# Token tiles stationary, weights moving, in every product of the accumulating bank

## The chip, the cores and the metric

The kernel runs on one core of one Trainium2 chip. The metric is the device time of one execution in microseconds (us). Before the change it is 1341.89 us, the median of three runs (1336.09 to 1342.46).

## The reference

A two-layer network runs over 8 sequences of 512 tokens with 128 features, in float32. In each layer the normalized input goes through an attention and an expert network side by side, and both results are added to the residual:

```
x  = L0_attn_x                                   # (8, 512, 128)
xn = layernorm(x)
x  = x + L0_attn(rmsnorm(xn)) + L0_ffn(xn)       # windowed attention of 64 tokens, 16 heads; 8 gated experts, weighted by a router
xn = layernorm(x)
x  = x + L1_attn(xn) + L1_ffn(xn)                # causal attention with rotary embedding, 16 heads; 8 GELU experts, the best one chosen
```

The last step of each branch is a product with a weight matrix of 128 output features: `w_out` of the attention (eight 128x128 pieces in layer 0, one in layer 1), `Wd` and `W2` of the eight experts, and the bias `b2` chosen by the router. These are the products that the change touches. All of a layer's are summed into the same 512 x 128 result of one sequence.

## The kernel before

The kernel is written by hand, engine by engine, with semaphores. A loop over the 8 batches (sequences) holds in each turn the whole of both layers for one sequence. Tokens are kept in four tiles of 128 (NT = 4), either as rows (128 tokens on the partitions, `x`, `xn`, `hn`) or turned (128 features on the partitions, 512 tokens free, `xT`, `glc`, `oT`, `act`, `ocT`).

PSUM has eight banks. Seven rotate: `claims()` lists every job in TensorE's order with the semaphore that releases its bank, and `bank_plan()` gives each job the bank that was claimed longest ago; a claim is a wait of TensorE on the semaphore of the job that held the bank before. The eighth, `ysum`, accumulates the output of a layer. Each product into it has the weights as the stationary operand (loaded into the array, 128x128) and the 512 turned tokens as the moving one, so `ysum` holds the sum turned: features on the partitions. A float32 product is executed by TensorE as two passes, each a weight load and a matmul; the trace shows every product as x2.

Per batch these products are, in TensorE's order: `down0(e)` (L621) for eight experts and `out0(a, c)` (L631) for eight pairs of heads in layer 0; the bias (L745), `down1(e)` (L626) for eight experts and the product with `wo1` (L840) in layer 1: 26 in all.

At the end of each layer the sum is copied by ScalarE from `ysum` into `yT`, which is half of `act` (L922 and L968), turned back by TensorE with four transposes into a rotating bank (jobs y0, L719, and y1, L843; the transposes have line L510), and added to the residual by VectorE: `x1` at L1344, `yout` at L1437. After L1344 VectorE computes the moments (L1071, L1074), POOL the scales, and VectorE the normalized `xn1` (in `hn`, L1081), whose four tiles TensorE transposes (job x1T, L510); ScalarE copies it out (L851), and the router, the values (L734) and the rotary products follow.

TensorE executes strictly in the written order. Work of the next batch is laid into the gaps by hand: two of its eight query products (`queries`, three passes each, L501 to L503) go ahead of the eighth `down0`, the other six behind the y0 turn. At the end of a batch the order is: the transposes of `ocT`, two value products of the next batch, the product with `wo1`, the transposes of the router weights (`turn_weights`), y1, and then the next batch's `pm_scores` (L667, L668) and `scores` (L676, L680). The scores need rows of maxima that SP writes to DRAM and reads back (L420, L422). SP stores the output and loads the next residual (`x`) and the input after it (`xin`) once `out_ready` has come.

`down0(0)` waits for `y1_copied` of the batch before, and the tanh of expert 0 for `y1_turned`, because both share storage with the turn. The shared copy of ScalarE (L851) and the shared transpose (L510) serve many jobs, so the rows below tell them by their tiles.

Of the kernel before, what the change touches and what calls it, by code (L numbers as in the profile page):

```python
# [12 lines left out]
ALU = mybir.AluOpType  # L13
# [3 lines left out]
P = 128  # L17
BATCH = 8
S = 512
NT = S // P  # L20
# [6 lines left out]
CH = HH // 2  # L27
NE = 8
# [22 lines left out]
def sized_jobs(widths, order):  # L51
# [26 lines left out]
    "y0_copied": 1, "y0_turned": 1, "x1_ready": 1,  # L78
# [6 lines left out]
    "out1_added": 1, "hidden_made": 8, "gelu_made": 8, "down1_added": 8, "y1_copied": 1, "y1_turned": 1,  # L85
# [31 lines left out]
def claims():  # L117
# [4 lines left out]
    def add(b, job, sem, n):  # L122
        out.append(((b, job), sem, b * PER[sem] + START.get(sem, 0) + n))

# [34 lines left out]
    for b in range(BATCH):  # L159
# [24 lines left out]
        add(b, "y0", "x1_ready", 1)  # L184
# [38 lines left out]
        add(b, "y1", "out_ready", 1)  # L223
# [21 lines left out]
START = {"stored": 1, "y1_turned": 1, "y1_copied": 1}  # L245
# [3 lines left out]
def build(nc, ins, out):  # L249
    plan = PLAN  # L250
    with ExitStack() as ctx:
# [3 lines left out]
        sem = {name: ctx.enter_context(nc.semaphore(name)) for name in PER}  # L255
# [8 lines left out]
        ysum = banks[:, NB, :]  # L264

        def bank(b, job):
            return banks[:, plan[b, job][0], :]
# [12 lines left out]
        wo0 = sb("wo0", [P, H // 2, P], F32)  # L280
# [46 lines left out]
        x1 = x  # L327
# [29 lines left out]
        yT = act[:, 0, :]  # L357
# [122 lines left out]
        def _(pe):  # L480
# [24 lines left out]
            def turn(o, src, wait, dt=F32):  # L505

                o = o if dt == F32 else o.bitcast(BF16)
                for t in range(NT):
                    wait(t)
                    mm = pe.transpose(o[:, P * t:P * (t + 1)], src(t), (ident if dt == F32 else identb[:, :]))  # L510
                return mm


            def turn_h(up, claim):
                turn(claim("hT"), lambda t: hn[:, t, :], lambda t: pe.wait_ge(sem["h_ready"], up("h_ready", t + 1)))\
                    .then_inc(sem["hT_made"], 1)
# [85 lines left out]
            for b in range(BATCH):  # L602
# [13 lines left out]
                def down0(e):  # L616
                    pe.wait_ge(sem["glu_c"], up("glu_c", e + 1))
                    if e == 0:

                        pe.wait_ge(sem["y1_copied"], up("y1_copied", 0))  # L620
                    pe.matmul(ysum, wd[:, e, :], glc[:, e % 2, :], start=(e == 0), stop=(e == NE - 1),  # L621
                              skip_group_check=True).then_inc(sem["down0_added"], 1)

                def down1(e):
                    pe.wait_ge(sem["gelu_made"], up("gelu_made", e + 1))
                    pe.matmul(ysum, w2[:, e, :], act[:, e % 2, :], start=False, stop=False, skip_group_check=True)\  # L626
                        .then_inc(sem["down1_added"], 1)

                def out0(a, c):
                    pe.wait_ge(sem["oT_made"], up("oT_made", CH * a + c + 1))  # L630
                    pe.matmul(ysum, wo0[:, CH * a + c, :], oT[:, c % 2, :], start=False, stop=False,  # L631
                              skip_group_check=True).then_inc(sem["out0_added"], 1)
# [28 lines left out]
                for a in range(2):  # L661
# [54 lines left out]
                    if a and more:  # L716
                        queries(up_next, claim_next, 0, range(Q_FIRST))
                    down0(4 * a + 3)
                turn(claim("y0"), lambda t: yT[:, P * t:P * (t + 1)],  # L719
                     lambda t: pe.wait_ge(sem["y0_copied"], up("y0_copied", 1)) if t == 0 else None).then_inc(sem["y0_turned"], 1)  # L720
# [23 lines left out]
                pe.wait_ge(sem["y0_copied"], up("y0_copied", 1))  # L744
                pe.matmul(ysum, b2[:, :], ohT, start=True, stop=False, skip_group_check=True)  # L745
# [94 lines left out]
                pe.matmul(ysum, wo1, ocT, start=False, stop=True, skip_group_check=True).then_inc(sem["out1_added"], 1)  # L840
                if more:
                    turn_weights(up_next, claim_next)
                turn(claim("y1"), lambda t: yT[:, P * t:P * (t + 1)],  # L843
                     lambda t: pe.wait_ge(sem["y1_copied"], up("y1_copied", 1)) if t == 0 else None).then_inc(sem["y1_turned"], 1)
# [3 lines left out]
        def _(scalar):  # L848
            def copy(up, dst, src, made, n, done):
                scalar.wait_ge(sem[made], up(made, n))  # L850
                scalar.activation(dst, src, ACT.Copy).then_inc(sem[done], 1)  # L851
# [26 lines left out]
            for b in range(BATCH):  # L878
                up, up_next, more = upto(b), upto(b + 1), b + 1 < BATCH

                def tanh0(e):
                    scalar.wait_ge(sem["gate_made"], up("gate_made", e + 1))
                    if e >= 2:
                        scalar.wait_ge(sem["glu_a"], up("glu_a", e - 1))
                    if e == 0:

                        scalar.wait_ge(sem["y1_turned"], up("y1_turned", 0))
                    scalar.activation(act[:, e % 2, :], bank(b, ("gate", e)), ACT.Tanh, scale=0.5).then_inc(sem["tanh_made"], 1)  # L888
# [33 lines left out]
                copy(up, yT, ysum, "down0_added", NE, "y0_copied")  # L922
# [45 lines left out]
                copy(up, yT, ysum, "out1_added", 1, "y1_copied")  # L968
# [89 lines left out]
        def _(dve):  # L1058
# [226 lines left out]
            for b in range(BATCH):  # L1285
# [56 lines left out]
                dve.wait_ge(sem["y0_turned"], up("y0_turned", 1))  # L1342
                dve.wait_ge(sem["residual_loaded"], up("residual_loaded", 16))
                dve.tensor_tensor(x1[:, :, :], x[:, :, :], bank(b, "y0").rearrange("p (t d) -> p t d", t=NT), ALU.add)\  # L1344
# [91 lines left out]
                dve.wait_ge(sem["y1_turned"], up("y1_turned", 1))  # L1436
                dve.tensor_tensor(yout[:, :, :], x1[:, :, :], bank(b, "y1").rearrange("p (t d) -> p t d", t=NT), ALU.add)\  # L1437
# [86 lines left out]
```

## Time and profile before

| | us |
|---|---|
| median of three runs | 1341.89 (1336.09 to 1342.46) |
| the profiled execution | 1339.7 |
| its span | 1338.0 |
| granted TensorE clock, mean | 0.974 |

The profile is of one execution. Its span is the time from the first to the last instruction of the core; the profiled execution is 1.7 us longer. The granted clock is a share of 2.4 GHz and takes two values here, 1.00 and 0.50. Times in rows are in us from the start of the span unless marked ns.

### The profile page before, as it was taken

The numbers are of one execution on the slowest core, as the hardware profiler recorded it, in microseconds if no ns is written. First come the engines' busy times: TensorE is split into PE (matmuls) and PEld (weight loads), VectorE is DVE, ScalarE is ACT, GpSimd is POOL, SyncE is SP. The second block draws the span as 40 slices with busy tenths as digits, with TensorE's granted clock in tenths as the row PEclk, the third lists the DMA queues.
The fourth block names the chain that finished last, engine by engine and source line by source line (L and its number), as shares of the span: only waits on it lengthen the run. The fifth ranks groups of instructions, "written<-read, shape, count | busy, mean of one in ns | idle before, by whom it ended". The sixth has DMA issues, their size and how long they took to land.

```text
span 1338.0 us, 24287 instructions
## 1 busy us (share of the span) xinstructions
PE 1165.2 (87%) x9488; PEld 698.8 (52%) x9488; DVE 846.5 (63%) x1895; ACT 556.9 (42%) x1001; POOL 303.3 (23%) x599
## 2 busy tenths in 40 slices
PE   2589988999889998899889998899988998889877
PEld 2456544656445654556446554465644565455543
DVE  7854686647854587545865478564775459754563
ACT  0243336333554336533364334633355432653135
POOL 6121014220250104310142202412034110421013
PEclk9889999999999999999999999999999999999898
DMA  6000120003000030000300012000300003000030
GB/s 240 17 1 3 41 56 16 13 1 83 15 26 2 1 84 14 26 2 24 73 3 25 2 61 37 26 3 1 83 15 26 2 1 84 14 18 2 28 69 10
DMA packets 34625, 41.82 MB, mean 31 GB/s; under 512 B 3560, under 2 KB 29296, under 8 KB 34480
## 3 DMA queue, kind: packets, MB, share of 16 engines
q1 hardware_dynamic: 34512, 40.27, 11.3%
q8 instruction: 76, 1.25, 0.4%
q14 instruction: 37, 0.30, 0.1%
HBM read 25.06 MB, written 15.20 MB: 30 GB/s over the span
## 4 chain that ended last, share of the span: by engine, by line
PE 56%; DVE 25%; DMA 7%; ACT 5%; issue 3%; POOL 2%; SPq 1%; POOLq 0%; DVEq 0%; ACTq 0%
DMA KS<-scratch 5%; PE banks L501 5%; PE banks L502 5%; PE banks L503 5%; PE banks L657 4%; PE banks L621 4%; DVE mx L1398 4%; PE banks L510 4%; PE banks L775 3%; PE banks L631 3%; PE banks L803 3%; PE banks L787 3%; PE banks L680 3%; PE banks L696 2%; POOL big L1032 2%
## 5 line engine op out<-in xcount | busy, mean ns | idle before, releaser
L1398 DVE TENSOR_REDUCE mx<-banks 128x1 f32<-128x384 f32 (+3 forms) x352 | 204.1, 631 | 46.5 <-PE banks L775 44.7
L958 ACT ACTIVATE big<-banks 128x512 f32<-128x512 f32 (+1 forms) x352 | 176.9, 560 | 121.6 <-PE banks L787 119.0
L1050 POOL TENSOR_SCALAR_AFFINE_SELECT big<-big 128x128 f32<-128x128 f32 (+2 forms) x352 | 123.0, 350 | 447.1 <-ACT big L958 437.2
L851 ACT ACTIVATE big<-banks 128x512 f32<-128x512 f32 x192 | 113.9, 599 | 126.8 <-PE banks L503 113.2
L1032 POOL TENSOR_SCALAR_AFFINE_SELECT big<-big 64x512 f32<-64x512 f32 x128 | 83.9, 655 | 344.3 <-ACT big L904 329.5
L775 PE MATMUL banks<-KS,QS 96*128 96x384 bf16 (+3 forms) x512 | 117.4, 300 | 0.0
L787 PE MATMUL banks<-QS,KS 98*128 98x256 bf16 (+3 forms) x512 | 113.1, 300 | 3.8 <-DMA QS<-mrows 3.8
L1293 DVE SCALAR_TENSOR_TENSOR glu<-act,banks 128x512 f32<-128x512 f32 x64 | 43.9, 686 | 108.8 <-ACT act L888 107.2
L803 PE MATMUL banks<-big 128*32 128x512 f32 (+3 forms) x1024 | 95.5, 445 | 13.4 <-POOL big L1050 13.1
L939 ACT ACTIVATE act<-banks,small 128x512 f32<-128x512 f32 x64 | 44.0, 688 | 142.2 <-PE banks L503 142.2
L1308 DVE TENSOR_TENSOR oT<-banks,spread 128x512 f32<-128x512 f32 x64 | 44.3, 692 | 91.9 <-PE banks L631 62.7
L888 ACT ACTIVATE act<-banks 128x512 f32<-128x512 f32 x64 | 38.3, 599 | 147.3 <-PE banks L503 147.1
L904 ACT ACTIVATE big<-banks 64x512 f32<-64x512 f32 x128 | 75.9, 593 | 14.0 <-PE banks L680 11.2
L621 PE MATMUL banks<-glc,wd 128*128 128x512 f32 x128 | 70.3, 631 | 6.5 <-DVE glc L1300 6.5
L772 PE MATMUL banks<-mask,identb 128*128 128x128 bf16 x384 | 74.4, 221 | 0.0
L501 PE MATMUL banks<-hTs,aq 128*128 128x512 f32 x128 | 56.0, 438 | 15.2 <-DVE gpm L1264 15.2
L626 PE MATMUL banks<-act,w 128*128 128x512 f32 x128 | 66.8, 603 | 0.0
L680 PE MATMUL banks<-big,hT 128*64 128x512 f32 x256 | 65.9, 594 | 0.0
L787 PEld LDWEIGHTS banks<-QS,KS 98*128 98x128 bf16 x512 | 44.9, 99 | 39.5 <-issue 13.4
L1122 DVE CAST big<-big 128x512 f16<-128x512 f32 x128 | 50.2, 425 | 21.1 <-ACT big L851 20.9
L631 PE MATMUL banks<-oT,wo 128*128 128x512 f32 x128 | 61.8, 605 | 0.4
L657 PEld LDWEIGHTS banks<-big 128*64 128x64 f32 x1024 | 55.6, 137 | 12.1 <-issue 12.1
(237 smaller groups left out, 2287.8 us busy)
## 6 DMA issues: line engine op xcount, KB each, us to landing
scratch<-big SPq DMA_DIRECT2D x16, 384.0 KB, 2.6
QS<-scratch SPq DMA_DIRECT2D x32, 192.0 KB, 3.8
KS<-scratch SPq DMA_DIRECT2D x32, 192.0 KB, 5.1
scratch<-big SPq DMA_DIRECT2D x16, 256.0 KB, 2.2
xin<-in_x SPq DMA_DIRECT2D x8, 256.0 KB, 3.5
x<-in_x SPq DMA_DIRECT2D x8, 256.0 KB, 3.2
scratch<-big SPq DMA_DIRECT2D x16, 128.0 KB, 1.8
out<-hn SPq DMA_DIRECT2D x8, 256.0 KB, 2.5
```

The costliest lines, as they stand in the source:

```text
L501: pe.matmul(o, w[0], m[0], start=first, stop=False, skip_group_check=True)
L621: pe.matmul(ysum, wd[:, e, :], glc[:, e % 2, :], start=(e == 0), stop=(e == NE - 1), skip_group_check=True).then_inc(sem["down0_added"], 1)
L657: mm = pe.matmul(o[DH0 * r:DH0 * (r + 1), P * t:P * (t + 1)], v[:, t, DH0 * h:DH0 * (h + 1)], PT[:, t, h, :], start=False, stop=True, skip ...
L680: mm = pe.matmul(o[SEG * w:SEG * (w + 1), :].rearrange("p (h q) -> p h q", h=HH), hT[:, k:k + SEG], q32[:, :, k:k + SEG], start=False, sto ...
L775: mm = pe.matmul(o[:, w * j:w * (j + 1)], QS[0:MROW, g % LOADED, h0 + j, P * t:P * (t + 1)], KS[0:MROW, g % LOADED, h0 + j, 0:w], start=Fa ...
L787: mm = pe.matmul(o[:, w * j:w * (j + 1)], KS[0:MROW + 2, g % LOADED, h0 + j, P * i:P * (i + 1)], QS[0:MROW + 2, g % LOADED, h0 + j, P * i: ...
L803: mm = pe.matmul(o[32 * h:32 * h + 32, P * i:S], v1[:, i, GH * g + h, :], ring[:, (NEJ * g + n) % RING, w * (h - h0):w * (h - h0 + 1)], st ...
L851: scalar.activation(dst, src, ACT.Copy).then_inc(sem[done], 1)
L958: scalar.activation(ring[:, m % RING, 0:w * k], bank(b, ("scores1", m))[:, 0:w * k], ACT.Exp)\
L1032: pool.affine_select(out=block_, in_=block_, compare_op=ALU.is_ge, fill=0.0, base=0, pattern=[[0, HH], [1, SEG]], channel_multiplier=-1).t ...
L1050: pool.affine_select(out=block_, in_=block_, compare_op=ALU.is_ge, fill=0.0, base=0, pattern=[[0, k], [1, P]], channel_multiplier=-1).then ...
L1398: dve.reduce_max(mx1[:, 0, t, h0:h0 + k], bank(b, ("rough1", slot))[:, 0:w * k].rearrange("p (h k) -> p h k", h=k), AX)\
```

## The change

Every product into `ysum` is done tile by tile: 128 tokens are the stationary operand, the weights (128 columns) the moving one, and the result of token tile t goes to columns 128t to 128t + 127 of the bank. `ysum` then holds the sum with tokens on the partitions, as `x` is laid out. A product is four calls of 128 columns in place of one of 512. ScalarE's two copies, the jobs y0 and y1 with their transposes, and their four semaphores go; VectorE adds the residual directly from `ysum`. `down0(0)` now waits for `out_ready` of the batch before (VectorE's addition has read the bank), and the bias of layer 1 for `x1_ready`. The tanh of expert 0 no longer waits for the turn.

```diff
@@ claims() @@
-        add(b, "y0", "x1_ready", 1)
...
-        add(b, "y1", "out_ready", 1)
...
-START = {"stored": 1, "y1_turned": 1, "y1_copied": 1}
+START = {"stored": 1}
...
-        yT = act[:, 0, :]
@@ TensorE @@
+            def add_product(tokens, w, first, last):
+                for t in range(NT):
+                    mm = pe.matmul(ysum[:, P * t:P * (t + 1)], tokens[:, P * t:P * (t + 1)], w, start=(first and t == 0), stop=last,
+                                   skip_group_check=True)
+                return mm
...
                 def down0(e):
                     pe.wait_ge(sem["glu_c"], up("glu_c", e + 1))
-                    if e == 0:
-                        pe.wait_ge(sem["y1_copied"], up("y1_copied", 0))
-                    pe.matmul(ysum, wd[:, e, :], glc[:, e % 2, :], start=(e == 0), stop=(e == NE - 1),
-                              skip_group_check=True).then_inc(sem["down0_added"], 1)
+                    if e == 0 and b:
+                        pe.wait_ge(sem["out_ready"], up("out_ready", 0))
+                    add_product(glc[:, e % 2, :], wd[:, e, :], e == 0, e == NE - 1).then_inc(sem["down0_added"], 1)
                 def down1(e):
-                    pe.matmul(ysum, w2[:, e, :], act[:, e % 2, :], start=False, stop=False, skip_group_check=True)\
-                        .then_inc(sem["down1_added"], 1)
+                    add_product(act[:, e % 2, :], w2[:, e, :], False, False).then_inc(sem["down1_added"], 1)
                 def out0(a, c):
-                    pe.matmul(ysum, wo0[:, CH * a + c, :], oT[:, c % 2, :], start=False, stop=False,
-                              skip_group_check=True).then_inc(sem["out0_added"], 1)
+                    add_product(oT[:, c % 2, :], wo0[:, CH * a + c, :], False, False).then_inc(sem["out0_added"], 1)
...
-                turn(claim("y0"), lambda t: yT[:, P * t:P * (t + 1)],
-                     lambda t: pe.wait_ge(sem["y0_copied"], up("y0_copied", 1)) if t == 0 else None).then_inc(sem["y0_turned"], 1)
...
-                pe.wait_ge(sem["y0_copied"], up("y0_copied", 1))
-                pe.matmul(ysum, b2[:, :], ohT, start=True, stop=False, skip_group_check=True)
+                pe.wait_ge(sem["x1_ready"], up("x1_ready", 1))
+                add_product(ohT, b2[:, :], True, False)
...
-                pe.matmul(ysum, wo1, ocT, start=False, stop=True, skip_group_check=True).then_inc(sem["out1_added"], 1)
+                add_product(ocT, wo1, False, True).then_inc(sem["out1_added"], 1)
                 if more:
                     turn_weights(up_next, claim_next)
-                turn(claim("y1"), lambda t: yT[:, P * t:P * (t + 1)],
-                     lambda t: pe.wait_ge(sem["y1_copied"], up("y1_copied", 1)) if t == 0 else None).then_inc(sem["y1_turned"], 1)
@@ ScalarE @@
-                    if e == 0:
-                        scalar.wait_ge(sem["y1_turned"], up("y1_turned", 0))
...
-                copy(up, yT, ysum, "down0_added", NE, "y0_copied")
...
-                copy(up, yT, ysum, "out1_added", 1, "y1_copied")
@@ VectorE @@
-                dve.wait_ge(sem["y0_turned"], up("y0_turned", 1))
+                dve.wait_ge(sem["down0_added"], up("down0_added", NE))
                 dve.wait_ge(sem["residual_loaded"], up("residual_loaded", 16))
-                dve.tensor_tensor(x1[:, :, :], x[:, :, :], bank(b, "y0").rearrange("p (t d) -> p t d", t=NT), ALU.add)\
+                dve.tensor_tensor(x1[:, :, :], x[:, :, :], ysum.rearrange("p (t d) -> p t d", t=NT), ALU.add)\
                     .then_inc(sem["x1_ready"], 1)
...
-                dve.wait_ge(sem["y1_turned"], up("y1_turned", 1))
-                dve.tensor_tensor(yout[:, :, :], x1[:, :, :], bank(b, "y1").rearrange("p (t d) -> p t d", t=NT), ALU.add)\
+                dve.wait_ge(sem["out1_added"], up("out1_added", 1))
+                dve.tensor_tensor(yout[:, :, :], x1[:, :, :], ysum.rearrange("p (t d) -> p t d", t=NT), ALU.add)\
                     .then_inc(sem["out_ready"], 1)
```

## Rows read from the trace of the kernel before

**Rows 1.** The page: busy us (share of the span) and instructions of each engine.
```profile
PE 1165.2 (87%) x9488; PEld 698.8 (52%) x9488; DVE 846.5 (63%) x1895; ACT 556.9 (42%) x1001; POOL 303.3 (23%) x599
```

**Rows 2.** The page: shares of the chain that ended last, by engine.
```profile
PE 56%; DVE 25%; DMA 7%; ACT 5%; issue 3%; POOL 2%; SPq 1%; POOLq 0%; DVEq 0%; ACTq 0%
```

**Rows 3.** Chain of waits, middle of the third batch: start us, us, what.
```profile
457.73 1.14 PE banks L621 x2
...
458.89 0.61 ACT act L851
...
459.63 0.63 PE banks L510 x4
```

**Rows 4.** Timeline, same place: start us, us, engine, line, operation, [idle before <-releaser].
```profile
460.02 0.48 PE L501 MATMUL banks<-hTs,aq 128*128 128x512 f32 x1
460.30 0.69 DVE L1344 TENSOR_TENSOR x<-x,banks 128x512 f32<-128x512 f32 x1 [2.62 <-PE banks L510]
...
463.80 1.12 DVE L1081 TENSOR_SCALAR hn<-x,mv,sc 128x128 f32<-128x128 f32 x4 [1.49 <-POOL sc L980]
...
464.31 0.99 PE L510 MATMUL banks<-small,hn 128*128 128x128 f32 x4
```

**Rows 5.** Chain of waits: a transfer of maxima, a batch's end, the kernel's end.
```profile
184.51 1.50 DMA QS<-mrows
...
543.18 0.61 ACT act L851
...
1332.67 0.61 ACT act L851
...
1334.54 0.69 DVE hn L1437
```

**Rows 6.** Timeline, end of the third batch and start of the fourth.
```profile
542.07 0.22 SPq L422 DMA_DIRECT2D QS<-mrows  x1
542.12 1.02 PE L840 MATMUL banks<-spread,small 128*128 128x512 f32 x2
542.98 0.39 PE L510 MATMUL banks<-identb,wpx 128*128 128x128 bf16 x4
...
543.41 0.41 DVE L1221 COPY wT<-banks 24x512 bf16<-24x512 bf16 x1 [2.84 <-PE banks L510]
...
544.39 0.38 PE L667 MATMUL banks<-gmT,selpm 128*128 128x512 bf16 x1
544.59 0.69 DVE L1437 TENSOR_TENSOR hn<-x,banks 128x512 f32<-128x512 f32 x1 [0.77 <-PE banks L510]
...
545.56 0.41 PE L676 MATMUL banks<-QS,neg 98*64 98x512 bf16 x2
...
552.51 0.69 DVE L1293 SCALAR_TENSOR_TENSOR glu<-act,banks 128x512 f32<-128x512 f32 x1 [1.29 <-ACT act L888]
```

**Rows 7.** Chain of waits: a product of the bank, and L734.
```profile
419.43 0.86 PE banks L621 x2
...
467.10 1.87 PE banks L734 x8
```

**Rows 8.** Line L621: durations min/median/max in ns, first and last start in us, form.
```profile
L621 PEld LDWEIGHTS banks<-glc,wd x128: 186/188/191, 84.2 to 1247.2; 128*128 128x128 f32 x128
L621 PE MATMUL banks<-glc,wd x128: 591/593/697, 84.2 to 1247.6; 128*128 128x512 f32 x128
```

**Rows 9.** Timeline, second batch: the weight loads of L730.
```profile
308.81 0.97 PEld L730 LDWEIGHTS banks<-small,xT 128*128 128x128 f32 x8 [0.94 <-ACT big L851]
```

**Rows 10.** Windows: PE, PEld, DVE, ACT, POOL busy (x), PEclk, DMA, GB/s.
```profile
308.80:309.78 0.98, 0.94 (x9) 0.97 (x9) 0.94 (x2) 0.00 (x0) 0.00 (x0) 1.00 0.00 0
467.08:468.80 1.72, 1.72 (x10) 1.72 (x10) 1.18 (x7) 0.00 (x0) 0.00 (x0) 0.50 0.00 0
699.12:702.53 3.41, 3.41 (x9) 2.41 (x8) 0.00 (x0) 1.72 (x3) 0.00 (x0) 0.50 0.03 10
```

**Rows 11.** Window of L734 alone, first batch: PE busy (x), PEld busy (x), PEclk.
```profile
152.54:152.98 0.44, 0.39 (x3) 0.42 (x4) 1.00 0.14 37
```

More of the change, by code:

```diff
@@ L77 @@
     "glu_a": 8, "glu_b": 8, "glu_c": 8, "down0_added": 8,
-    "y0_copied": 1, "y0_turned": 1, "x1_ready": 1,
+    "x1_ready": 1,
     "stats1": 4, "moments1": 4, "scales1": 2, "xn1_ready": 4, "x1T_made": 1, "x1T_copied": 1, "splits1": 2,
@@ L84 @@
     "values1_made": NT * NG, "pv1_copied": NG // 2, "o1_turned": NG // 2, "o1_ready": NG, "ocT_made": 1, "ocT_copied": 1,
-    "out1_added": 1, "hidden_made": 8, "gelu_made": 8, "down1_added": 8, "y1_copied": 1, "y1_turned": 1,
+    "out1_added": 1, "hidden_made": 8, "gelu_made": 8, "down1_added": 8,
     "out_ready": 1, "stored": 16,
```

## The prediction

> **What bounds the kernel now.** I read the page first, the totals and then the chain that ended last. TensorE is busy 87% of the span, and no other engine over 63% [rows 1]. The chain gives TensorE 56%, VectorE 25%, and 5% to ScalarE [rows 2]. So it is neither one full engine nor free time everywhere: a chain that is mostly TensorE in program order, with short passages through other engines. Two questions follow. What do the products cost in the new form, and what are the passages worth in which the bank's sum is copied and turned?
>
> For the passages I read the chain of one middle batch (the third, 386 to 543 us) and the timeline around them. In the chain, after the last `down0` ends (457.73 + 1.14 = 458.87), come ScalarE's copy (0.61), 0.13 until TensorE has seen it, and four transposes (0.63) before anything else moves [rows 3]. The same sequence stands behind the product of `wo1` at the end of the batch: the copy at 543.18 [rows 5], four transposes, and only then the next batch's first matmul, L667 at 544.39 [rows 6]. The reader is to see that TensorE waits there on a copy of its own result.
>
> **The change, part by part.** The sum is made against the profiled execution, 1339.7 us (span 1338.0 and 1.7 around it). It lies 2.2 under the median of the runs, 1341.9, within their spread of 1336.1 to 1342.5.
>
> *1. The handover in the middle of a batch (y0), 8 times.* Before: product ends 458.87, VectorE's addition starts 460.30 [rows 4]. After: VectorE waits for the product itself. The reader of a finished product in the trace starts 0.02 us after it on ScalarE (458.89 [rows 3]); I allow VectorE 0.05. The product ends 0.04 later than now (part 3), so the addition starts at 458.96 and not 460.30: 1.34 us. Is something else late then? Three things meet at the transposes of `x1T` (L510 on `hn`, 464.31). VectorE's normalization moves the whole 1.34, since everything between is its own chain and POOL's two small steps. TensorE has six query products (18 matmuls) to do first; they start 460.02 [rows 4], and would start where the product leaves the array. A matmul of L621 lasts 0.593 [rows 8], but two take 0.86, 0.43 each [rows 7], so the array is free 0.16 ahead of the end of 458.87; with the 0.04 more that is 458.75, 1.27 earlier. ScalarE's copies of the queries follow TensorE at its pace and lose a copy of 0.60 ahead of them. The fourth transpose waits for the fourth tile of `hn`, not for queries (the transposes begin at 464.31, the tile is ready at 463.80 + 1.12 = 464.92 [rows 4]), so VectorE's 1.34 decides if TensorE follows, and I take 1.3. In the last batch there are no queries, and VectorE's part counts alone: 1.3 as well. Sum: 8 x 1.3 = 10.4. Behind it the chain runs through VectorE's rope and the loads from `scratch` at fixed distances; nothing there has a date of its own (SP issues each transfer when its semaphore comes), so the gain is kept. Bounds: nothing at all if a fixed date lay behind, 1.43 (458.87 to 460.30) at the most.
>
> *2. The handover at the end of a batch (y1), 7 times, and once at the end.* Now TensorE works on `wo1` from 542.12, turns the weights at 542.98, waits for the copy, turns y1 and starts L667 at 544.39 [rows 6]. After: the four bf16 transposes of the weights take their 0.22 (their share between 542.98 and the end of issue; they are 0.219 long and follow each other at 0.057, L510 on `wpx`: 0.39 for four [rows 6]), then L667. So L667 starts at 542.98 + 0.04 + 0.22 = 543.24 in place of 544.39: 1.15. What could be late next: the maxima rows for `scores` (L676), whose last transfer is issued at 542.07 [rows 6]; such a transfer took 1.50 in the chain at 184.51 [rows 5], so it lands at 543.6, and L676 would start at 545.56 - 1.15 = 544.4. It has 0.8 to spare. ScalarE is free (its copy goes), POOL's zeroing is over, and the bank of `pm_scores` and those behind it were released longer ago, since two claims fewer stand in the rotation. VectorE's addition of the output now follows `copy_weights` (starts 543.41, 0.41 long) instead of the turned y1 at 544.59, 0.7 earlier; the loads behind it on SP (store, `x`, `xin`) move with it, and VectorE's first work in the next batch, the moments of `xin`, waits for them. It is followed by 1.29 of idle time ahead of L1293, ended by ScalarE [rows 6]; it loses 0.4 of that (1.15 less 0.7) and stays hidden. 7 x 1.15 = 8.0. At the very end nothing fills: from 1332.67, the copy, to 1334.54, the addition, is 1.87 [rows 5], of which 0.05 stays: 1.8.
>
> The new waits cost nothing where they stand. `down0(0)` now waits for `out_ready` of the batch before, done at 544.59 + 0.69 = 545.28 [rows 6], and itself comes behind L1293 and two more steps, after 552.51 [rows 6]. The product of `b2` waits for `x1_ready`, which TensorE's own transposes of `x1T` have long needed.
>
> *3. The products.* There are 26 per batch (8 `down0`, 8 `out0`, 8 `down1`, `b2`, `wo1`). Today each is two pairs of weight load and matmul over 512 columns: on the chain 0.86 when TensorE runs through (L621 at 419.43 [rows 7]), with the drain behind it where another engine waits 1.14 [rows 3]. In the new form it is eight pairs, 128x128 f32 loaded and 128 columns moved. The same form is in the kernel: L734, `xT` loaded and `wv1` moved, 8 pairs for four tiles. Most of it runs at half the clock: 1.87 for eight on the chain [rows 7] at a granted 0.50 (1.2 GHz) [rows 10]. In the first batch its beginning is at 2.4 GHz: four loads in 0.42 us there, clock 1.00 [rows 11]; and L730, the same loads with 8 columns moved, does eight in 0.97 [rows 9], also at 1.00 [rows 10]: with 0.19 for one load (L621's, the same form [rows 8]) they are (0.97 - 0.19) / 7 = 0.111 apart. I take 0.112. Loads and matmuls therefore overlap, and the pair costs what the load costs: 8 x 0.112 = 0.90 for 0.86, 0.04 more. Bounds: nothing (0.86, if both pass at array pace), and 0.157 per pair = 1.26 per product if they go like the four f32 transposes with their drain (0.63 / 4 [rows 3]). I take 0.04, since L734 is the form itself. On the chain of the batch I count 16 of the 26: seven of L621, six of L631, two of L626 and that of L840; the others, such as the six `down1` while the loads from `scratch` run, are hidden. Two of the 16 are already in parts 1 and 2. 14 x 0.04 x 8 = 4.5 us lost.
>
> The Trainium skill (TensorE: Matmul & The Clock Gate, section Back-to-back issue gap) speaks against this: it says a real stream of load and matmul pairs at 128 columns sustains about 81 ns per matmul where the isolated gap is 56, that is 1.45 times. Laid on the 0.112 here as an estimate from that page it gives 1.30 us a product and 56 us more in all, a slower kernel. By that rule the trace does not agree: the four loads of L734 at full clock and the 0.111 of L730 [rows 9, 11] show no such stretch.
>
> *4. The clock.* It falls to 0.50 for short stretches: around L734 in the third batch, and in a batch's tail at 699 us [rows 10]. Ahead of L734 TensorE had only short transposes and the 8-column products. A stretch around L734 costs the chain about 1.0 (1.87 [rows 7] for 0.90). With 0.8 us of idle time less ahead of the queries they may become rarer; with everything moved they may fall elsewhere. I put 0 and keep -8 (8 x 1.0, all gone) and +13 (8 more of 3.4 us, the length of the one at 699, in TensorE's own passages, 1.7 each) as ends.
>
> Sum: -10.4 - 8.0 - 1.8 + 4.5 = -15.7 us. 1339.7 - 15.7 = 1324.0 from the profiled execution, 1326.2 from the median; I say 1325.
>
> **The rivals.**
> A. *The short pairs don't overlap.* Loads of tokens are not hidden behind 128 columns: at the 0.157 of the transposes [rows 3], 0.40 more for each of the 16 x 8 = 128 products on the chain, +51; less the 20 of the handovers, 1341.9 + 31 = 1373. If load and matmul alternated in full, at the 1.87 that L734 shows at half clock, +129 and 1451. It decides from 20.2 / 128 = 0.16 more per product, 0.127 per pair in place of 0.112. For it: the eightfold pairs come in longer rows than L734's. Against it: L734 and L730 [rows 9, 11]. The rule of the Trainium skill weighed above goes this way.
> B. *One handover is hidden.* Another wait takes over at the end of a batch, the maxima rows or the copies of the weights, and the 8.0 fall away: 1333. For it: the transfer is only 0.8 from being the last. Against: that 0.8.
> C. *The clock takes it back.* One more stretch at 1.2 GHz per batch, +13: 1338, no change. Against: there is less idle time, not more.
> D. *The clock gives more.* The stretches around L734 go: 1317.
>
> **How the numbers follow.** Forecast 0.70, with a range of its own of 1318 to 1332; A 0.08; B 0.09; C 0.07; D 0.06. Half a per cent (6.7 us) is about what a measurement of this kernel can tell from no change. Faster by more than that: the forecast, B, D and a little of C, 0.86; within it: most of C and the mildest of A, 0.07; slower: A, 0.07. The range leaves out A and part of C: 1313 to 1337.
>
> **What would show it.** Right: L1344 starts 0.05 to 0.1 after the last matmul of the eighth `down0`; L667 follows the transposes of the weights at once; no ScalarE copy to `act` in the chain; loads of the new products 0.11 apart at clock 1.00; VectorE's idle time before L1344 about 1.3 shorter; successive batches about 2 us closer. Wrong: products on the chain of 1.0 us and more, a wait in front of L676 for the rows, or more slices with a low granted clock. The prediction fails as a whole if a product takes over 1.02 us.

## The result and the profile after

The changed kernel takes 1325.05 us (median of four, 1322.88 to 1327.68) against 1341.39 for the kernel before in the same rounds: a ratio of 0.9887, 95% interval 0.9852 to 0.9921, 16.3 us less. Measured again, it took 1323.39 against 1340.74 (0.9877, 0.9860 to 0.9895). The forecast was 1325 in 1313 to 1337. Its profiled span is 1321.6, 16.4 less than before.

The page of the changed kernel: busy time by engine, then the chain that ended last.

```profile
PE 1154.0 (87%) x10585; PEld 813.6 (62%) x10672; DVE 846.2 (64%) x1895; ACT 548.5 (42%) x985; POOL 303.3 (23%) x599
...
PE 59%; DVE 26%; ACT 4%; DMA 4%; issue 4%; POOL 2%; SPq 0%; POOLq 0%; DVEq 0%; ACTq 0%
```

Against [rows 1, 2]: the weight loads grew from 698.8 to 813.6 us, since every product now loads eight times, and the time of TensorE's matmuls did not grow. ScalarE lost 16 instructions, the copies. The chain still belongs to TensorE and VectorE. An engine's share of the span tells nothing of the gain; the places do.

The middle of the third batch, the chain of waits of the changed kernel (start us, us, what), for [rows 3]:

```profile
457.49 0.70 DVE glc L1291
458.18 0.04 issue
458.23 1.16 PE banks L514 x8
459.39 0.23 PE banks L498
```

The eighth `down0` is now L514 (the shared line of all products), eight pairs in 1.16 where two took 1.14. Behind it no copy and no transposes stand, but the first query product of the next batch. The timeline of the same place, for [rows 4]:

```profile
459.42 0.69 DVE L1335 TENSOR_TENSOR x<-x,banks 128x512 f32<-128x512 f32 x1 [1.25 <-PE banks L514]
...
462.92 1.12 DVE L1072 TENSOR_SCALAR hn<-x,mv,sc 128x128 f32<-128x128 f32 x4 [1.48 <-POOL sc L971]
...
463.43 0.98 PE L507 MATMUL banks<-small,hn 128*128 128x128 f32 x4
```

From the first matmul of the product to VectorE's addition it is 1.19 us (458.23 to 459.42); before it was 2.57 (457.73 to 460.30). From the addition to the normalized tiles it is 3.50 in both, so the 1.38 arrives whole at the transposes of `x1T`.

The end of the same batch, timeline of the changed kernel, for [rows 6]:

```profile
540.63 0.22 SPq L419 DMA_DIRECT2D QS<-mrows  x1
540.70 1.05 PE L514 MATMUL banks<-small,spread 128*128 128x128 f32 x8
...
541.59 0.39 PE L507 MATMUL banks<-identb,wpx 128*128 128x128 bf16 x4
542.01 0.41 DVE L1212 COPY wT<-banks 24x512 bf16<-24x512 bf16 x1 [2.88 <-PE banks L507]
542.03 1.02 PE L668 MATMUL banks<-hT,gpm 128*128 128x512 f32 x2
542.35 0.67 DVE L1428 TENSOR_TENSOR hn<-x,banks 128x512 f32<-128x512 f32 x1
542.98 0.11 PEld L676 LDWEIGHTS banks<-QS,neg 98*64 98x64 bf16 x2 [0.76 <-DMA QS<-mrows]
542.98 0.41 PE L676 MATMUL banks<-QS,neg 98*64 98x512 bf16 x2
```

The weight load of L676 in the kernel before:

```profile
545.55 0.11 PEld L676 LDWEIGHTS banks<-QS,neg 98*64 98x64 bf16 x2 [0.76 <-issue]
```

From the product with `wo1` to L676 it is 2.28 (540.70 to 542.98), before 3.44 (542.12 to 545.56): 1.16 less. The record of L667 is missing in this batch. The rows of maxima are now the last thing that L676 was waiting for, but they don't delay it: its weight load stands idle for 0.76 in both kernels, and L676 starts 0.95 behind L668 in both. The margin is thin, though. The transfer issued at 540.63 landed at 542.61 by the trace's semaphore records, 0.37 ahead of L676. And the end of the kernel, chain of waits, for [rows 5]:

```profile
1316.02 2.09 PE banks L514 x8
1318.11 0.02 issue
1318.13 0.69 DVE hn L1428
```

From the end of the product to the addition it is 0.02 us, in place of the copy and the transposes. This product runs at 1.2 GHz and takes 2.09, exactly what it took in its old form there.

**Where the 16.4 went.** I cut both spans at the starts of the same instructions in each batch and added up:

| stretch, summed over the batches | before | after | |
|---|---|---|---|
| start to the first L696 (the sums of the denominators) | 82.3 | 84.0 | +1.6 |
| L696 of the first half to L696 of the second (8 products) | 324.4 | 325.9 | +1.5 |
| from there to the addition `x1` (8 products, handover) | 181.5 | 171.6 | -9.9 |
| `x1` to the first rough scores of layer 1 | 222.4 | 217.8 | -4.6 |
| these to the last product of the values | 377.0 | 376.9 | 0.0 |
| from there to the next batch's first L696 (7 times) | 138.8 | 135.6 | -3.1 |
| the same to the end of the kernel | 11.5 | 9.6 | -1.9 |

The batches' own values sit on a few levels. The second to last line is 19.4 or 20.9 before, and 18.24 or 19.83 after. The levels are those of the clock: windows of the changed kernel over the tails of four batches (PE, PEld, DVE, ACT, POOL busy, then PEclk):

```profile
226.90:230.20 3.30, 3.30 (x11) 2.72 (x12) 0.20 (x1) 1.19 (x2) 0.00 (x0) 0.50 0.04 10
383.90:387.20 3.30, 3.30 (x13) 2.90 (x12) 0.00 (x0) 1.52 (x3) 0.00 (x0) 0.50 0.06 15
694.60:697.90 3.30, 3.15 (x15) 3.03 (x15) 0.11 (x1) 1.10 (x2) 0.00 (x0) 0.50 0.04 10
...
1162.20:1165.50 3.30, 3.30 (x13) 2.89 (x12) 0.00 (x0) 1.50 (x3) 0.00 (x0) 0.50 0.04 10
```

The reader is to see the granted 0.50. I call such a piece of time a slow stretch. Before, the first seven batches each had one at L734 and two had one in the tail, which is what lies between the last product of the values and the next batch's first L696. After, two have it at L734's place or just behind it and five in the tail, where it costs more: 19.84 less 18.24, 1.6 us a piece. In the tails 4.9 is missing (7 x 1.15 = 8.05 expected, 3.1 seen), and that is the three more slow tails at 1.6. From the router product of layer 1 (L730) to the first rough scores the first seven batches took 152.8 together and now take 149.1, 3.7 less for five slow stretches less, about 0.7 each; the other 0.8 or 0.9 of the 4.6 came in the last batch. The two shifts nearly cancel. (Lines of the table are rounded each by itself.)

### The profile page after: what moved, and what is told of

It is laid out like the page before. It is cut to its first block, busy times and chain, and to the rows that moved or that the text cites. A ratio compares the mean times of both kernels' runs of the same rounds, so it can differ in the third digit from the quotient of the medians.

```text
span 1321.6 us, 26525 instructions
## 1 busy us (share of the span) xinstructions
PE 1154.0 (87%) x10585; PEld 813.6 (62%) x10672; DVE 846.2 (64%) x1895; ACT 548.5 (42%) x985; POOL 303.3 (23%) x599
## 4 chain that ended last, share of the span: by engine, by line
PE 59%; DVE 26%; ACT 4%; DMA 4%; issue 4%; POOL 2%; SPq 0%; POOLq 0%; DVEq 0%; ACTq 0%
PE banks L514 11%; PE banks L498 6%; DVE mx L1389 5%; PE banks L499 5%; PE banks L500 5%; PE banks L657 4%; PE banks L773 4%; PE banks L801 4%; PE banks L507 3%; PE banks L785 3%; PE banks L680 3%; DMA KS<-scratch 2%; PE banks L696 2%; POOL big L1023 2%; ACT big L897 2%
## 5 line engine op out<-in xcount | busy, mean ns | idle before, releaser
L514 PE MATMUL banks<-wd,glc 128*128 128x128 f32 x512 | 72.3, 284 | 6.4 <-DVE glc L1291 6.4
L514 PEld LDWEIGHTS banks<-wd,glc 128*128 128x128 f32 x512 | 63.3, 191 | 18.3 <-DVE glc L1291 12.4
L514 PEld LDWEIGHTS banks<-w,act 128*128 128x128 f32 x512 | 66.6, 192 | 6.8 <-ACT act L931 2.3
L514 PE MATMUL banks<-w,act 128*128 128x128 f32 x512 | 68.5, 277 | 0.0
L498 PE MATMUL banks<-hTs,aq 128*128 128x512 f32 x128 | 53.8, 420 | 15.2 <-DVE gpm L1255 15.2
```

The lines of the kernel that those rows point to most:

```text
L498: pe.matmul(o, w[0], m[0], start=first, stop=False, skip_group_check=True)
L514: mm = pe.matmul(ysum[:, P * t:P * (t + 1)], tokens[:, P * t:P * (t + 1)], w, start=(first and t == 0), stop=last, skip_group_check=True)
```

## Experiments

### Each half of the change by itself

`form_only` has the new products and the old handovers:

```diff
 # the kernel before, with add_product() as in the change
-pe.matmul(ysum, wd[:, e, :], glc[:, e % 2, :], start=(e == 0), stop=(e == NE - 1), ...)
+add_product(glc[:, e % 2, :], wd[:, e, :], e == 0, e == NE - 1)      # the other four likewise; copies and turns stay
```

> The kernel before with all 26 products per batch in the new form (token tiles stationary, weights moving), and both handovers left as they were: copy, four transposes, addition. The sum is turned once too often, so the output has another layout. My theory (a pair of load and matmul costs 0.111 us, a product 0.89 for 0.86, 16 of 26 on the chain): 0.03 to 0.04 x 128 = 4 to 5 us slower than before, about 1345.5. Rival, pairs that don't overlap or spread out (1.0 us and more a product): 18 us or more slower, and then the handovers must be worth 35. Rival, the form is free: no difference, and the handovers are worth 16 and not 20.

Measured: 1345.75, ratio 1.0029 (1.0011 to 1.0047), 3.9 us slower. The new form costs what the pair price says. In the trace each of the two parts of a batch that hold eight products is 0.18 us longer in every full batch (40.61 to 40.79, 22.86 to 23.04), so 0.023 a product.

`hand_only` has the old products and the new handovers:

```diff
 def add_product(tokens, w, first, last):
-    for t in range(NT):
-        mm = pe.matmul(ysum[:, P * t:P * (t + 1)], tokens[:, P * t:P * (t + 1)], w, ...)
-    return mm
+    return pe.matmul(ysum, w, tokens, start=first, stop=last, skip_group_check=True)
```

> The changed kernel with every product back in one call of 512 columns, weights stationary; VectorE still adds the residual straight from the bank, so tokens and features are mixed up in the output. My theory: the handovers alone, 8 x 1.38 + 7 x 1.15 + 1.8 = 21 less, about 1320, which is 4 to 5 under the changed kernel. Rival, the form is free: as fast as the changed kernel, 1325. If this and form_only do not add up to the whole (-16.3), the two parts act on each other.

Measured: 1322.85, ratio 0.9855 (0.9835 to 0.9876), 19.1 faster than before. With form_only's +3.9 that makes -15.2 for the measured -16.3: the parts add up within the intervals. VectorE's wait ahead of `x1` shows the first handover alone. Each row tells who waits, for whom, us in total, times, and the longest. The waits of the kernel before:

```profile
DVE x L1344 <- PE banks L510: 21.0, 8, 2.6
```

Of form_only:

```profile
DVE x L1348 <- PE banks L510: 21.3, 8, 2.7
```

Of hand_only:

```profile
DVE x L1332 <- PE banks L513: 9.8, 8, 1.2
```

And of the changed kernel:

```profile
DVE x L1335 <- PE banks L514: 10.0, 8, 1.3
```

The first difference, 21.0 to 10.0, is 1.38 a batch; the form adds 0.2 to 0.3 in eight.

### One handover at a time

`direct_mid` keeps the copy and the turn at the end of a batch, `direct_end` those in the middle; both have the new products.

> Products in the new form, the sum of layer 0 added straight from the bank, the sum of layer 1 still copied, transposed and added (so its part is turned once too often in the output). My theory: form_only less 8 x 1.38 = 11 us: about 1334.5. Rival, that the gain in the middle is hidden by the query products of the next batch: little under form_only. Steps in the trace: x1 added 1.3 us earlier after the eighth down0; a batch's tail as long as before.

> Mirror of direct_mid: the sum of layer 0 is copied, transposed and added (turned once too often), that of layer 1 added straight from the bank. My theory: form_only less 7 x 1.15 + 1.8 = 10 us: about 1335.5. Rival, that another wait (the rows of maxima, ahead of L676) takes over at the end of a batch: no more than 2 under form_only.

Measured: direct_mid 1339.85, ratio 0.9975 (0.9957 to 0.9994), from 1331.9 to 1341.9 in ten runs; direct_end 1336.17, ratio 0.9954 (0.9938 to 0.9970). direct_end is 9.6 under form_only, as expected. direct_mid is only 5.9 under it and not 11, a miss by the time. Its profile shows the handover in place (L696 to `x1` 21.63 for form_only's 23.03, 1.40 in all eight batches, 11.2 us). What is lost lies elsewhere. Windows of direct_mid, columns as above:

```profile
310.90:313.90 3.00, 3.00 (x10) 2.52 (x9) 1.78 (x3) 1.31 (x2) 0.00 (x0) 0.50 0.00 0
468.00:471.00 3.00, 3.00 (x8) 2.35 (x8) 2.12 (x4) 0.86 (x1) 0.00 (x0) 0.50 0.00 0
488.40:491.40 3.00, 3.00 (x14) 2.35 (x12) 1.89 (x3) 0.07 (x1) 0.00 (x0) 0.50 0.28 44
543.00:546.00 3.00, 3.00 (x10) 2.43 (x10) 0.00 (x0) 1.19 (x2) 0.00 (x0) 0.50 0.04 11
628.40:631.40 3.00, 2.92 (x9) 2.56 (x10) 1.54 (x3) 1.62 (x3) 0.00 (x0) 0.50 0.03 5
```

The granted clock is 0.50 at L734's place in the second, third and fourth batch (310.9, 468.0, 628.4), in the third also among the rough scores (488.4) and in the tail (543.0). In the whole profiled execution L734's place, or the products just behind it, has one in each of the first seven batches, where form_only's has three. From `x1`'s router product (L730) to the first rough scores the seven batches take 155.9 us together and in form_only 151.2, 4.7 more; from there to the last product of the values it is 1.9 more, 1.5 of it in the batch with the stretch among the rough scores (48.8 for 47.3). 11.2 less 4.7 less 1.9, with 2.9 gained at the start and in the last batch, is the 7.5 by which the two spans differ (1334.9, 1342.4). direct_end has a slow stretch there in each of the first seven batches too (155.1 for form_only's 151.2), but only one of full length in the tails, so part of its agreement with the forecast is luck. Both steps are confirmed; their worth in time depends on where the slow stretches come to lie. Why they come to lie at L734 more often in these kernels is not settled.

### The copy and the turn told apart

```diff
+copy(up, yC, ysum, "down0_added", NE, "y0_copied")        # ScalarE; yC = glu, free at both places
 ...
+copy(up, yC, ysum, "out1_added", 1, "y1_copied")
 ...
+dve.wait_ge(sem["out_ready"], up("out_ready", 1))         # behind the addition of the output
 ...
-dve.wait_ge(sem["down0_added"], up("down0_added", NE))
-dve.tensor_tensor(x1, x, ysum, ALU.add)
+dve.wait_ge(sem["y0_copied"], up("y0_copied", 1))
+dve.tensor_tensor(x1, x, yC, ALU.add)
```

> The changed kernel with ScalarE's two copies left in: the bank is copied into SBUF (into glu, free at both places) and VectorE adds the residual from there; no transposes. It splits the handover into copy and turn. My theory: in the middle VectorE's chain decides, so the copy costs 0.61 and 0.05 of waiting there, 8 x 0.66; at a batch's end TensorE no longer waits for the copy and it is hidden, except in the last batch: 0.66. Together 6 us over the changed kernel, 1330. Rival, TensorE's query products decide in the middle: no more than 1 us. Rival, ScalarE's copy ahead of its other work delays both places: 12.

Measured: 1333.87, ratio 0.9941 (0.9924 to 0.9958), by the ratios 7 to 9 over the changed kernel, for 6 expected. The chain of waits in the middle of a batch:

```profile
458.62 1.17 PE banks L515 x8
459.80 0.02 issue
459.82 0.61 ACT glu L848
460.43 0.02 issue
460.45 0.70 DVE x L1338
```

The copy stands in VectorE's path with 0.63, in all eight batches (L696 to `x1` 22.26 for 21.63), 5.0 us. So of the 1.38 the copy had 0.63 and the four transposes with their wait 0.75. At a batch's end it is hidden: the undisturbed tails are 18.23 and 18.24. At the kernel's end it costs 0.6. Of the 11.0 between the two profiled spans (1332.6, 1321.6) the handover and the end make 6.0; one more slow tail, six for five, makes 1.4, and 3.5 lie between `x1` and the last product of the values, where three of the first seven batches have a slow stretch for two. What of that comes from the copy and what from the clock is open.

### How much of the products is on the path

```diff
 # twice_l0: the 16 products of layer 0 are issued twice; twice_l1: the 8 down1
-add_product(glc[:, e % 2, :], wd[:, e, :], e == 0, e == NE - 1)
+add_product(glc[:, e % 2, :], wd[:, e, :], e == 0, False)
+add_product(glc[:, e % 2, :], wd[:, e, :], False, e == NE - 1)
```

> The changed kernel with each of the 16 products of layer 0 computed twice (the sum has them twice). It weighs how many are on the chain. My theory: 13 or 14 of 16 in every batch, 0.89 each: 8 x 12 = 95 us slower, about 1419; a pair still costs 0.111 in a row of 16. Rival, that longer rows of pairs spread out: over 16 x 8 x 0.89 = 114.

> The changed kernel with each of the 8 down1 products computed twice (the sum has them twice). My theory: two of eight are on the chain (the two among the rough scores), the others lie in the time in which the loads from scratch and VectorE's rope are waited for: 8 x 2 x 0.89 = 14 us slower, about 1338. Rival, all are hidden: no difference. Rival, the cover is thinner than their 5.3 us: over 25.

Measured, one execution each: twice_l0 1421.95, 97 over the changed kernel; the two stretches grow by 6.68 and 5.56 in each batch, 12.2, which is 13.7 products of 0.89. A long row keeps the price (chain of waits of twice_l0):

```profile
447.92 4.91 PE banks L514 x44
```

44 pairs in 4.91, 0.112 each (a part of a row of 64). There is no spreading out.

twice_l1 took 1364.12, 39 more and not 14. From `x1`'s router product (L730 before) to the first rough scores it is 24.05 for 20.9 without a slow stretch, and from there to the last product of the values 2.4 to 3.4 more (49.5 to 50.6 for about 47.0). Five of the eight `down1` stand ahead of the rough scores, 4.45 us twice over. In the changed kernel TensorE's idle time there is 1.48 (ended by the load from `scratch`):

```profile
486.11 0.39 PE L773 MATMUL banks<-KS,QS 96*128 96x128 bf16 x4 [1.48 <-DMA KS<-scratch]
```

So the cover is about 1.4 of the 4.45, and the three others are on the path (3 x 0.89 = 2.7). The third rival, a thin cover, held. The two parts add up to 47; 6 of it came back in the tails, where this execution has one slow stretch of full length and the changed kernel's five. What the change adds to the five is 5 x 0.023 = 0.12 us, and that fits under the 1.4. "Hidden" was true of this addition and false as a general statement.

### Filling TensorE's idle time

If the slow stretches come from the gaps in TensorE's work, they should go when the gaps are filled. In the changed kernel it stands idle in every tail, waiting for the normalized heads (2.56 us for the expectation below, which counts from where the matmul before leaves the array; 2.40 by the row). The first slow tail, timeline:

```profile
226.79 1.04 PE L507 MATMUL banks<-small,spread 128*128 128x128 f32 x4 [2.40 <-DVE spread L1381]
```

`fill_end` puts matmuls there whose result is overwritten:

```diff
+o = claim("ocT")
+if more:
+    for _ in range(11):
+        pe.matmul(o, identb[:, :], mask1[:, :], start=True, stop=True, skip_group_check=True)
-turn(claim("ocT"), ...)
+turn(o, ...)
```

> The changed kernel once more, as the reference of this chip for the three that follow. About 1325.

> The changed kernel with 11 matmuls of 512 columns (identity times a mask, bf16, into the bank that the transposes of ocT overwrite afterwards) laid into the 2.56 us in which TensorE waits for the normalized heads at the end of a batch; about 0.216 each, 2.4 in all. Theory: the stretches at 1.2 GHz that stand in five of the seven tails come from TensorE's idle time there, and cost 1.6 us each (a tail of 10.6 for 9.0); filled, they go, about 8 us less: 1317. Rival, that they come from the place in the schedule and not from this gap: they stay or move elsewhere, no difference. Rival, that the filling delays the transposes: 7 x 0.2 or more slower.

`fill_both` adds three behind the transposes of `x1T`, ahead of L730, where it waits 0.9 for ScalarE's copy:

```diff
 # fill_end, and:
+for _ in range(3):
+    pe.matmul(o, identb[:, :], mask1[:, :], start=True, stop=True, skip_group_check=True)    # o = claim("z1")
```

> As fill_end, and 3 such matmuls (0.65 us) in the 0.9 in which TensorE waits for xT ahead of the router product of layer 1, where the other stretches fall. Theory: the stretches around the values product (732) go too; in the changed kernel only two batches have them, so 1 to 2 us under fill_end, more if fill_end has moved stretches there. Rival: no difference from fill_end.

`fill_all` also fills the last batch, whose work is not overlapped with a next one:

```diff
 # fill_both, and:
+if not more:
+    for _ in range(18):          # ahead of the transposes of x1T
+        pe.matmul(o, identb[:, :], mask1[:, :], start=True, stop=True, skip_group_check=True)
 ...
+for _ in range(11 if more else 5):       # ahead of the turn of the heads
```

> As fill_both, and in the last batch 18 such matmuls (3.9 us) ahead of the transposes of x1T, where no query products of a next batch are, and 5 ahead of the last transposes of ocT. Theory: the 10 us at 1.2 GHz behind that place in the last batch go, and with them 1.5 us, and about 1 at the very end; 2 to 3 us under fill_both. Rival: no difference.

Measured on one chip, the kernel before at 1340.74: the changed kernel 1323.39, fill_end 1319.09 (ratio to before 0.9843, 0.9829 to 0.9858), fill_both 1320.14 (0.9857, 0.9840 to 0.9873), fill_all 1317.07 (0.9822, 0.9800 to 0.9844).

The place where they stand in fill_end, timeline:

```profile
532.77 2.55 PE L836 MATMUL banks<-mask,identb 128*128 128x512 bf16 x11
535.24 0.65 PE L507 MATMUL banks<-small,spread 128*128 128x128 f32 x4
...
537.13 1.05 PE L514 MATMUL banks<-small,spread 128*128 128x128 f32 x8
538.02 0.39 PE L507 MATMUL banks<-identb,wpx 128*128 128x128 bf16 x4
538.25 0.38 PE L667 MATMUL banks<-gmT,selpm 128*128 128x512 bf16 x1
```

(L667 has its record here: 1.12 behind the product's start, before 2.27; the prediction's 1.15 to the hundredth.) All seven tails are 18.18 to 18.19 us. The slow stretches in the tails are gone; the same holds for fill_both, fill_all and fill_more below: in the four profiles none of 28 filled tails has one, and every one takes 18.16 to 18.19. Five of seven had one in the changed kernel and six of seven when it was measured again. So the mechanism is shown there. 4.3 us came of it and not 8. In the profile the tails are 8.3 shorter, but fill_end has four slow stretches at or just behind L734's place and one among the rough scores (48.66 for 47.0): from `x1` to the rough scores it takes 3.1 more and from there to the values 2.0. fill_both gave nothing over fill_end that the intervals tell. Its profile, of the fastest of its four executions (1315.74), has no slow stretch between 80 us and the last batch; the other three took 1319.9 to 1322.2 and have no profile. fill_all took 1.0 off the end (9.63 to 8.66), but in its profiled execution the last batch is no shorter: the long slow stretch behind `x1` (10.2 us in the changed kernel) is gone, but one of 3.4 and one of 6.8 came later, and from the rough scores to the values it takes 50.84 for 47.72. So I filled the gaps in layer 1 too:

```diff
 # fill_all, and in layer 1:
+for _ in range({0: 4, 3 * NMJ: 3}.get(m, 0)):        # ahead of the rough scores of group 0 and group 3
+    pe.matmul(o, identb[:, :], mask1[:, :], start=True, stop=True, skip_group_check=True)
 ...
+o = claim(("maxT1", g))
+for _ in range(5 if g < 2 else 0):
+    pe.matmul(o, identb[:, :], mask1[:, :], start=True, stop=True, skip_group_check=True)
```

> fill_all with more of the same matmuls where TensorE idles in layer 1: 4 (0.86 us) ahead of the first rough scores of a batch, 3 ahead of those of the fourth group, where it waits for the loads from scratch (1.6 and 1.2 us of idle time in the changed kernel), and 5 (1.1) ahead of the turned maxima of the first two groups (1.5 each). fill_all had 1.2 GHz in two or three of its batches there, 1.6 us each. Theory: they go, 3 to 4 us under fill_all, about 1314. Rival: no difference, since few are left. Rival: where the idle time is shorter than the filling it delays the path, 1 us or more slower per batch.

Measured: 1309.67 against 1342.69 (0.9764, 0.9741 to 0.9787). The page of fill_more, busy time and the granted clock in 40 slices:

```profile
PE 1197.3 (92%) x10828; PEld 822.3 (63%) x10932; DVE 845.7 (65%) x1895; ACT 548.2 (42%) x985; POOL 302.3 (23%) x599
...
PEclk9889999999999999999999999999999999999999
```

The reader is to see no slice below 9 behind the third, where the changed kernel has an 8 in the third from the end. Between 80 us and the last batch the profiled execution has no slow stretch; from the first L696 of one batch to that of the next it is 153.9 to 154.8 us, and 143.2 from the last one to the end, for 154.3 to 157.7 and 146.3 in the changed kernel. It is the fastest of the kernels tried, 33 us under the kernel before: about half from the change and half from matmuls that compute nothing. The kernel before was not tried with its gaps filled. The expectation for fill_more, 1314, was too high. In the profiles fill_more is 8.4 shorter than fill_all between the rough scores and the values and 2.4 shorter ahead of them, more than the few slow stretches of fill_all's profile were priced at.

## Why the prediction was right, and where its steps missed

*Handover in the middle:* 1.34 forecast for the addition and 1.3 for what follows; measured 1.38 at the addition, and 1.40 to 1.42 between equal products (22.86 to 21.45 in hand_only). VectorE's chain decides, as said; copy_kept shows it, since TensorE's queries did not need the copy there and the time rose all the same. 10.4 forecast, 11.2 found (L696 to `x1` in all eight batches: 181.5 before, 170.3 in hand_only).

*Handover at the end:* 1.15 forecast, 1.15 measured, and at the kernel's end 1.8 forecast, 1.9 measured (11.5 to 9.6). The rows of maxima did not become the wait (rival B), but they came closer than said: the transfer took 1.98 and not 1.50, and the margin was 0.37 and not 0.8.

*Products:* the price of a pair was read rightly from L734 and L730 (0.111 against 0.112 in the long row). The term came out somewhat over-sized: 4.5 forecast, 3.9 measured in form_only, 2.9 of it in the two stretches of layer 0. At 0.111 a pair a product is 0.03 longer than the 0.86 of [rows 7] and not 0.04, and 0.023 is what the eight in a row show. Rival A is refuted by form_only and by twice_l0. The pair's price can also be seen from the other side: 512 columns of the old product took 0.43 [rows 7], so 128 columns ask 0.108 by themselves, and a pair of 0.111 is little more than its columns. The rule of the Trainium skill (TensorE: Matmul & The Clock Gate, Back-to-back issue gap) that pairs in a stream cost 1.45 times the isolated gap does not agree with this case: a pair takes 0.112 in a row of 44, 1.04 times the 0.108.

*Cover of `down1`:* the prediction called six hidden and two on the chain. The run shows five, with 1.4 us of cover, and three on the path. It changed nothing here because the change asked for 0.12 of the 1.4.

*Clock:* put at 0, with ends of -8 and +13. Behind the start the sum was about 0 (-4.6 and +4.9), but not because nothing happened: slow stretches left L734's place, where one costs about 0.7 (the prediction said 1.0), and came up in the tails, where one costs 1.6 (it said 1.7). That they may fall elsewhere was said, where was not; that the two cancel is luck. In the tails TensorE stood idle for 2.40 us ahead of the fall to 0.50; with that gap filled the granted clock stays at 1.00. The rule of the Trainium skill (TensorE: Matmul & The Clock Gate, Part 1: The HAM clock gate) that TensorE runs at half its clock unless it is kept busy goes with this; by that rule the trace agrees.

*The start:* 1.6 us later up to the first L696, not forecast, and ahead of anything the change touches. It is mostly the clock again. The first query products start at 40.70 before and 40.85 after. A matmul of theirs lasts 0.63 at first and 0.39 later; it comes down to 0.39 at 43.8 before and only at 46.1 after, and the first transposes behind them start at 53.20 and 54.27, 1.07 apart. The rest arises behind 72 us, where a slow stretch lasts to 74.5 before and to 76.7 after. The profiled executions of the other kernels reach the first L696 between 82.7 and 84.6.

*The sum:* -15.7 forecast, -16.4 between the two profiled spans. By parts: -11.2 in the middle, -8.05 and -1.9 at the ends, +2.9 for the products of layer 0, and +1.9 of the clock and the start (4.9 - 4.6 + 1.6; the -4.6 also holds the products of layer 1, about 1 by form_only). The handovers gave 0.9 more and the products cost 1.6 less than forecast, and the clock took most of that back. So the mechanism was right, and that the total came so close is in part luck.

## To carry to other kernels

Choose the orientation of an accumulated product so that its sum comes out as its reader wants it: a copy and a turn stand on the path with their waits (here 1.4 and 1.15 us a time), while eight short pairs instead of two long ones cost 0.02 to 0.03. Price the short pairs from a row of the same form at full clock, and test a cover by doubling what it hides before calling anything hidden. When a kernel bound by TensorE has idle gaps (here 0.9 to 2.4 us), look at the granted clock behind each and try to fill them with matmuls that compute nothing: here that was worth about as much as the change, though filling the longest gap alone gave 4.3.

## What was not expected of the hardware

An f32 weight load of 128x128 and a matmul of 128 columns run side by side at 0.111 us a pair without a break over 44 pairs. In the tails slow stretches came behind gaps of 2.4 us in TensorE's work, and the same gap does not always bring one: five of seven tails in the changed kernel, one of full length in direct_end and in twice_l1, whose tails have the same gap. The slow stretches move from place to place when a batch gets 1 to 3 us shorter. They may be what spreads the runs of one kernel (direct_mid ran from 1331.9 to 1341.9, while the two parts of its change repeat to 0.02 us in the first seven batches), but that is not shown: fill_more, with hardly any slow stretch in its profile, still ran from 1306.6 to 1314.3.
